# Half 1's routing and places moved behind half 0's last sorted pair, and a projection contracted over 128 rows

## The edit

The projection back takes all 128 rows of `enh` against a `w_outs` with a copy for each pair of images, zero in the other pairs' rows. `route(1)` moves from half 0's pair loop to just ahead of the expert loop, and half 1's counts, ranks, places, addresses, owners and weights into the loop's first steps, with banks of their own. No pair of half 1 is sorted before step 5; all 16 are sorted in steps 5 to 20. The first transposes of half 1 come a step earlier. The zeroing of `y_parts` moves from GpSimd to VectorE, and the third result store behind the loop's stores.

```diff
-PAST_AFTER, OWNERS_AFTER, ROUTE_AFTER = 4, 8, 7
-COUNTS_AFTER, RANKS_AFTER, PLACES_AFTER = 12, 13, 14
-UPFRONT, SORT_STEPS = 2, 19
+PAST_AFTER, OWNERS_AFTER, MEANS_AFTER = 4, 8, 6
+SORT_START, SORT_STEPS = 5, 16
+LOCAL_BANK, STEP_BANK, ADDR_BANK, OWNER_BANK = (0, 4), (1, 5), (2, 4), (3, 5)
+SIZES_AT = 8
...
-STORE_AFTER = {13: 0, 17: 1, 21: 2}
+STORE_AFTER = {13: 0, 17: 1}
...
-        w_outs = sb("w_outs", [P, P])
+        w_outs = sb("w_outs", [P, G, P])
...
-            left = HP - UPFRONT
-            return range(HP + UPFRONT + left * i // SORT_STEPS, HP + UPFRONT + left * (i + 1) // SORT_STEPS) if i < SORT_STEPS else range(0)
+            j = i - SORT_START
+            return range(HP + HP * j // SORT_STEPS, HP + HP * (j + 1) // SORT_STEPS) if 0 <= j < SORT_STEPS else range(0)
+
+        def octet_after(q):
+
+            k, i = q // NQ, q % NQ
+            if i == NQ - 2 and k + 1 < HALVES:
+                return OCTETS * (k + 1)
+            if k < HALVES and i % 2 == 0 and i < NQ - 1:
+                return OCTETS * k + i // 2 + 1
+            return None
+
+        def misc_of(k):
+
+            return bank[MISC_BANK] if k == 0 else bank[Y_BANK][:, BLK // 2:]
...
-            nc.scalar.copy(w_outs[:, :], bank[7][:, 0:P])
             for g in range(G):
                 rows = slice(2 * M * g, 2 * M * (g + 1))
+                nc.scalar.copy(w_outs[rows, g, :], bank[7][rows, 0:P])
...
-                    last = nc.tensor.matmul(bank[n % 3][:, u * P:(u + 1) * P], enh[rows, 2 * qx + qy, kt * P:(kt + 1) * P],
-                                            w_outs[rows, :], start=True, stop=True)
+                    last = nc.tensor.matmul(bank[n % 3][:, u * P:(u + 1) * P], enh[:, 2 * qx + qy, kt * P:(kt + 1) * P],
+                                            w_outs[:, g, :], start=True, stop=True)
...
+            experts = {}
             for n in range(HP):
                 if n == PAST_AFTER:
                     owners_for(0)
-                if n == COUNTS_AFTER:
-                    counts_for(1)
-                if n == RANKS_AFTER:
-                    ranks_for(1)
-                if n == PLACES_AFTER:
-                    places_for(1)
-                for a in range(2):
-                    sort_pair(n, a)
-                turn_first(n)
-            owners_for(1)
-            pe.wait_ge(mean_parts_done, 1)
-            nc.tensor.transpose(bank[0].bitcast(F16)[:, 0:P], mean_parts[:, :, :].rearrange("p a t -> p (a t)"), ident16[:, :]).then_inc(mean_rows_ps, 1)
-            for n in range(HP, HP + UPFRONT):
+                if n == MEANS_AFTER:
+                    pe.wait_ge(mean_parts_done, 1)
+                    nc.tensor.transpose(bank[0].bitcast(F16)[:, 0:P], mean_parts[:, :, :].rearrange("p a t -> p (a t)"), ident16[:, :]).then_inc(mean_rows_ps, 1)
+                if n == HP - 2:
+                    experts[0] = owners(0)
...
-            pe.wait_ge(owner_done, HALVES)
             pe.wait_ge(wsplit, 3)
-            pe.wait_ge(hott_done, HP + UPFRONT)
-            experts = {0: owners(0)}
+            pe.wait_ge(hott_done, HP)
             transpose_tokens(0)
+            counts_for(1)
             for q in range(HALVES * NQ + 1):
                 k, i = q // NQ, q % NQ
                 n = OCTETS * k + i // 2
                 if k < HALVES:
                     up(k, i, experts[n])
+                if q == 0:
+                    ranks_for(1)
+                if q == 1:
+                    places_for(1)
+                if q == 2:
+                    pe.wait_ge(misc_taken, HALVES)
+                if q == 3:
+                    owners_for(1)
...
-                if k < HALVES and i % 2 == 0 and n + 1 < HALVES * OCTETS:
-                    experts[n + 1] = owners(n + 1)
-                    pe.wait_ge(hott_done, HP + UPFRONT + sum(len(sorts_in(j)) for j in range(q)))
-                    transpose_tokens(n + 1)
+                if octet_after(q) is not None:
+                    later = octet_after(q)
+                    experts[later] = owners(later)
+                    pe.wait_ge(hott_done, HP + sum(len(sorts_in(j)) for j in range(q)))
+                    transpose_tokens(later)
...
+            nc.vector.memset(w_outs[:, :, :], 0.0)
...
-            sort_places(0)
+            group_counts(0)
+            local_places(0)
+            addresses(0)
             for n in range(HP):
                 if n == 1:
                     logits_out(1)
                 if n == 2:
                     experts_of_groups(0)
+                if n == 3:
+                    parts_of_mean()
                 if n == PAST_AFTER:
                     past_of(0)
                 if n == OWNERS_AFTER:
                     owners_of(0)
-                if n == ROUTE_AFTER:
-                    route(1)
-                one_hots(n)
-            sort_places(1)
-            past_of(1)
-            experts_of_groups(1)
-            parts_of_mean()
-            weights(1)
-            rows_of_mean()
-            owners_of(1)
-            for n in range(UPFRONT):
-                one_hots(HP + n)
-            for n in sorts_in(0):
+                    rows_of_mean()
                 one_hots(n)
             dve.wait_ge(wsplit, 3)
-            dve.wait_ge(owner_done, HALVES)
...
+            route(1)
+            group_counts(1)
             for k in range(HALVES):
                 for i in range(NQ):
                     q = NQ * k + i
...
                     if q + FETCH_AHEAD < HALVES * NQ:
                         fetch(q + FETCH_AHEAD)
                     if k == 0:
+                        if i == 0:
+                            local_places(1)
+                        if i == 1:
+                            addresses(1)
                         if i == 2:
+                            past_of(1)
+                            experts_of_groups(1)
+                            weights(1)
+                        if i == 3:
+                            owners_of(1)
                             slot_weights(0)
-                        if i == SORT_STEPS + 1:
+                        if i == SORT_START + SORT_STEPS + 1:
                             slot_weights(1)
                     else:
                         if i == 0:
                             dve.wait_ge(wloc_done, HALVES)
+                            for r in range(SORT_RING):
+                                dve.wait_ge(scattered[r], 16 * len(range(r, HALVES * HP, SORT_RING)))
+                            for r in range(SPLIT_RING):
+                                last = nc.vector.memset(y_parts[r].rearrange("g s a h c -> g (s a h c)"), 0.0)
+                            last.then_inc(parts_zero, 1)
...
-            for r in range(SORT_RING):
-                pool.wait_ge(scattered[r], 16 * len(range(r, HALVES * HP, SORT_RING)))
-            for r in range(SPLIT_RING):
-                last = nc.gpsimd.memset(y_parts[r].rearrange("g s a h c -> g (s a h c)"), 0.0)
-            last.then_inc(parts_zero, 1)
```

More of the change, by code:

```diff
@@ L275, in build @@
         local = sb("local", [P, HALVES, 2, HT])
-        addr_f = sb("addr_f", [P, HT])
+        addr_f, spare_base = sb("addr_f", [P, HT]), sb("spare_base", [P, HT])
         addr = sb("addr", [P, HALVES, HP], I32)
@@ L322, in build @@
         in_perm = sem("in_perm")
-        chosen_done, counts_ps, groups_done, sizes_ps, nblk_done, local_ps, local_done, addr_ps, addr_done = (
-            sem(n) for n in ("chosen_done", "counts_ps", "groups_done", "sizes_ps", "nblk_done", "local_ps", "local_done", "addr_ps",
+        chosen_done, counts_ps, groups_done, sizes_ps, nblk_done, local_ps, local_done, local_taken, misc_taken, addr_ps, addr_done = (
+            sem(n) for n in ("chosen_done", "counts_ps", "groups_done", "sizes_ps", "nblk_done", "local_ps", "local_done", "local_taken", "misc_taken", "addr_ps",
                              "addr_done"))
@@ L611, in _ @@
             act.wait_ge(wsplit, 3)
-            for n in range(HP + UPFRONT):
+            for n in range(HP):
                 for a in range(2):
@@ L615, in _ @@
                 hott_out(n, bank[HOTT_BANKS[n % 2]])
-                if n == COUNTS_AFTER:
-                    gap_exponential(1)
-                    load_table(ACT.Silu)
             def tokens_out(n):
@@ L667, in _ @@
             tokens_out(0)
+            gap_exponential(1)
+            load_table(ACT.Silu)
             for q in range(HALVES * NQ + 1):
@@ L678, in _ @@
                     y_out(before)
-                if k < HALVES and i % 2 == 0 and OCTETS * k + i // 2 + 1 < HALVES * OCTETS:
-                    tokens_out(OCTETS * k + i // 2 + 1)
+                if octet_after(q) is not None:
+                    tokens_out(octet_after(q))
                 for n in sorts_in(q):
@@ L768, in project_back @@
                 g, qx = n // 2, n % 2
-                rows = slice(2 * M * g, 2 * M * (g + 1))
                 pe.wait_ge(enh_done, qx + 1)
@@ L823, in window @@
```

(64 more changed lines are left out.)

## What the kernel has to compute

```python
x = x + _L0_conv_ref(_ln_c(x), w_in, w_out, bin_weights)
t = _to_tokens(x)
# _L0_ffn_ref on _ln_t(t):
probs = softmax(t @ gate_w + gate_b);  top_probs, top_idx = top_k(probs, 2)   # renormalised
h1 = einsum('bsd,edh->bseh', t, w1);   h2 = einsum('bsd,edh->bseh', t, w2)
out = t + sum_e dispatch[e] * ((silu(h1) * h2) @ w3[e])
```

## Baseline

| | before |
|---|---|
| median of 3 runs | 363.43 us (362.73 to 364.47) |
| profiled execution | 362.58 us, span 360.7 us |
| TensorE (PE) busy | 271.5 us (75%) |
| VectorE (DVE) busy | 244.0 us (68%) |
| ScalarE (ACT) busy | 208.8 us (58%) |
| GpSimd (POOL) busy | 99.4 us (28%) |
| mean granted TensorE clock | 0.815 of full speed |
| chain that ended last | PE 46%, DVE 27%, ACT 9%, issue 9%, DMA 4% |

### Its profile

One profiled execution on the slowest core, in us unless ns is written; L12 is line 12 of the kernel. 1 busy time (PEld: TensorE's weight loads), 2 busy tenths in 40 slices (PEclk: granted clock), 3 DMA queues, 4 the chain that ended last, 5 costly groups with the idle time before them and its releaser, 6 DMA issues.

```text
span 360.7 us, 8278 instructions
## 1 busy us (share of the span) xinstructions
PE 271.5 (75%) x2819; PEld 228.7 (63%) x2819; DVE 244.0 (68%) x658; ACT 208.8 (58%) x486; POOL 99.4 (28%) x96
## 2 busy tenths in 40 slices
PE   3969675857646467378999998695989789872885
PEld 3827354857234344277888988694988688862674
DVE  1972754579799987958587786631577756714795
ACT  4868844664047375347688887342666666632474
POOL 2007165231026163102222225006032220006650
PEclk9958995555765588559699999969699999995889
DMA  7996333331012021402334444325434453233541
GB/s 235 348 229 258 121 120 121 123 123 46 0 38 88 22 75 55 143 31 80 99 100 128 132 112 117 101 67 144 112 103 120 121 148 78 77 86 86 150 151 58
DMA packets 43343, 40.99 MB, mean 114 GB/s; under 512 B 26804, under 2 KB 38160, under 8 KB 42664
## 3 DMA queue, kind: packets, MB, share of 16 engines
q1 hardware_dynamic: 39976, 29.97, 28.4%
q0 software_dynamic: 3168, 10.50, 9.2%
q10 hardware_dynamic: 160, 0.01, 0.0%
HBM read 20.52 MB, written 19.95 MB: 112 GB/s over the span
## 4 chain that ended last, share of the span: by engine, by line
PE 46%; DVE 27%; ACT 9%; issue 9%; DMA 4%; another core or an unknown queue 1%; POOL 1%; DVEq 0%; SPq 0%; ACTq 0%; POOLq 0%
PE banks L990 11%; PE banks L977 6%; PE banks L1008 6%; PE banks L978 5%; DVE tok L1260 4%; PE banks L944 4%; PE banks L886 3%; PE banks L775 2%; DVE tok L1257 2%; DVE xs L1353 2%; PE banks L1000 2%; DVE ct L1067 2%; PE banks L894 1%; DVE ssq L1070 1%
## 5 line engine op out<-in xcount | busy, mean ns | idle before, releaser
L1342 DVE SCALAR_TENSOR_TENSOR power<-banks,fold 128x500 f32<-128x500 f32 (+1 forms) x50 | 33.0, 661 | 49.7 <-ACT fold L638 35.2
L1429 POOL DMA_INDIRECT sorted_x<-xs,addr x32 | 35.0, 1093 | 102.8 <-ACT xs L602 100.5
L990 PE MATMUL banks<-w_all,power 128*125 x388 | 54.3, 285 | 4.4 <-ACT filt L645 3.3
L1435 POOL DMA_INDIRECT xs<-sorted_y,back x32 | 31.7, 990 | 92.2 <-DMA sorted_y<-filt 46.8
L990 PEld LDWEIGHTS banks<-w_all,power 128*125 128x125 f32 x388 | 48.9, 198 | 6.6 <-issue 5.6
L602 ACT CAST xs<-banks 128x384 f16<-128x384 f32 x64 | 27.3, 443 | 38.3 <-PE banks L886 36.5
L653 ACT CAST xs<-xs 64x320 f16<-64x320 f32 x64 | 29.2, 456 | 32.4 <-DVE xs L1346 13.0
L1332 DVE COPY work<-w_all 128x512 uint16 (+1 forms) x194 | 39.5, 266 | 8.8 <-issue 8.5
L977 PE MATMUL banks<-shared,work 128*128 128x125 f16 x291 | 42.7, 234 | 3.5 <-ACT shared L630 2.3
L978 PE MATMUL banks<-shared,work 128*128 128x125 f16 x291 | 42.6, 233 | 0.0
L886 PE MATMUL banks<-shared,tok 128*64 128x131 f16 x320 | 25.5, 290 | 18.9 <-DVE tok L1260 18.5
(11 more groups left out here) (190 smaller groups left out, 556.9 us busy)
## 6 DMA issues: line engine op xcount, KB each, us to landing
sorted_x<-zeros SPq DMA_DIRECT2D x2, 3125.0 KB
w_raw<-sorted_x SPq DMA_DIRECT2D x24, 250.0 KB
sorted_y<-filt SPq DMA_DIRECT2D x24, 125.0 KB
sorted_y<-enh SPq DMA_DIRECT2D x24, 125.0 KB
w_raw<-in_L_ffn_w SPq DMA_DIRECT2D x5, 512.0 KB, 15.8
xs<-in_x SPq DMA_DIRECT2D x8, 256.0 KB, 4.4
out<-cen_sq SPq DMA_DIRECT2D x8, 256.0 KB
shared<-in_t_fwd SPq DMA_DIRECT2D x1, 1024.0 KB, 7.6
```

Of the source, the lines that this page charges most:

```text
L990: last = nc.tensor.matmul(y_bank(q)[0:BW, b * C:(b + 1) * C], hid[:, q % RING, b * BW:(b + 1) * BW], of_expert(experts[(q % NQ % 2) * QUAD ...
L1342: nc.vector.scalar_tensor_tensor(hid[:, q % RING, 0:w], bank[2 + q % 2][:, 0:w], HSCALE / WSCALE, gated[:, q % 2, 0:w], ALU.mult, ALU.mult ...
L1429: nc.gpsimd.indirect_dma_start(out=sorted_x[k].rearrange("(g s) c -> g (s c)", s=GRP), out_offset=bass.IndirectOffsetOnAxis(ap=addr[:, k, ...
L1435: nc.gpsimd.indirect_dma_start(out=yl[m % YL_RING].rearrange("g s c -> g (s c)"), out_offset=None, in_=sorted_y[k].rearrange("(g s) c -> g ...
```

## A guess before measuring

TensorE was taken to bound the projection and leave the loop little room; the sort, copy, scatter and load chain sets the loop's start. Sorting 3 us plus projection 3 on average gave 357.5 us, 8 times in 10 between 351 and 364.

## On the chip

Faster: a run takes 2.4% less time than it did.

| | before | after |
|---|---|---|
| median of 10 runs each | 363.67 us (360.01 to 365.52) | 354.41 us (352.51 to 357.69) |
| profiled execution, span | 362.58 us, 360.7 us | 357.54 us, 355.6 us |
| TensorE busy | 271.5 us | 273.2 us |
| VectorE busy | 244.0 us | 244.4 us |

The changed kernel takes 0.9761 of the time before (95% interval 0.9716 to 0.9806), 2.4% less. TensorE and VectorE are busy as long as before; what is gone is waiting. The profiled execution after is one of its longer ones, 3.1 us above the median, so it shows 5 us of the gain, not 9.

What follows compares the result with a forecast made beforehand.

Steps and rivals of the forecast that it cites:

- The start of the expert loop: Ahead of the expert loop: without half 1's routing and places, the first product comes near 144 us, 14 us earlier.
- the load: Before the first product: half 0's load takes 8.35 us from issue to first transpose, is put at 132 us, hides half 1's routing.
- Most is given back: In the loop: half 1's places and all 16 pairs take back most of 14 us; half 0 ends some 4 us earlier.
- the two more pairs in the loop: In the expert loop: all 16 later pairs, not 14, are sorted within it, costing nearly 3 us.
- The sorting part: Routing, places and pairs of half 1 moved: brings 3 us in all, between -1 and 8.
- The forecast's way to a slower kernel: Clock stays low in projection, TensorE waiting for places drops its clock, half 1's load waits for scatters: 366 us; slower by over 0.5%: 0.14.
- The later scatters: In the loop: half 1's last scatter is nearer to its first load, which can cost 1 to 3 us.
- The projection: TensorE bounds this stage; 128 occupied rows may raise its clock, up to 6 us at half a chance, 3 on average.
- the price ahead of it: Ahead of the projection: a bigger memset and three more ScalarE copies cost under 1 us.

## Afterwards

### Why the prediction was right: a wait that was filled, and less given back than forecast

**The main cause.** The gain comes from the sorting part of the change, and mostly from half 1's routing, which now fills a wait. These 8.5 us of VectorE stood in the way of half 0's sorted pairs (TensorE waited 8.04 us for one-hots behind it), and between those pairs and the first loaded tile TensorE has 7 us of waiting for scatter and load. Before, half 1's places and two of its pairs stood there, on the path and longer than the load. The change moves these into the loop and puts the routing into the wait. With the sorting part alone, the projection left as it was, the kernel took 353.21 us, 0.9675 of the time before; with the routing alone put back between half 0's pairs it took 362.87 us, 0.9871. The difference, 0.0196 of 366.25 us or 7.2 us (3 to 11 by the intervals, an estimate), is the larger part of the 11.9 us that the sorting part brings. With the routing back, VectorE was idle for 9.50 us in that wait, and the first product of the expert loop came at 150.6 us instead of 142.4. TensorE behind the routing, in the kernel before:

```profile
122.47 0.79 PE L886 MATMUL banks<-shared,tok 128*64 128x131 f16 x10 [8.04 <-DVE tok L1260]
```

**The start of the expert loop** was forecast near 144 us, 14 us earlier, and came at 143.39 us. Two sizes in that sum were off against each other: the load was taken to need 8.35 us from issue to the first transposes and needed 3.50, from 135.66 to 139.16 us (before, TensorE came to these transposes late, with only 2.01 us of idle time, and none of it put down to the load); and half 0's last one-hot ended at 128.5 us, not 126, with the load issued at 135.66, not 132. With the sorting part alone it ended at 127.0 us, so that 1.5 us come from the projection part.

**"Most is given back"** was the step that failed: of 14 us at the first product the forecast left 4 at the end of half 0. The direction was right: with the sorting part alone the lead fell from 15.9 us at the first product to 8.9 at the fifth, because half 1's places, addresses, weights and owners, 10 us of VectorE in the trace (12 were forecast), stand between the first products. But 7 us of 15.9 is less than half, and nothing more was lost: the lead was 10.5 us at the nineteenth product and 11.3 at the last. At the 25th product, half 0's last, it was 8.0 us, twice the 4 of the forecast; the two more pairs in the loop, put down as 3 us, can be part of the loss between the 19th and the 25th. At the 26th the lead is 12.0: that step took 1.30 us instead of 5.31, with half 1's first transposes a step earlier (the likely reason, not tried by itself). The first five steps, with no pair to sort, take up half 1's places; sorting then runs with TensorE busy 57.04 of 58 us. The sorting part was put at 3 us (-1 to 8) and brought 11.9.

The forecast's way to a slower kernel, a lower clock while TensorE waits for places, did come about in part: in the changed kernel the clock was 0.69 from 153 to 158 us and 0.50 from 158 to 164, after TensorE had been busy 3.67 and then 2.85 us of 5. It is contained in the 7 us; its own share is not measured.

**The later scatters** of half 1 were to cost 1 to 3 us. TensorE did wait for half 1's first load, 1.07 us with the sorting part alone and 1.16 us in the changed kernel:

```profile
223.50 0.99 PE L963 MATMUL banks<-ident,w_raw 100*128 100x100 f16 x10 [1.16 <-DMA w_raw<-sorted_x]
```

But the steps from the 22nd to the 26th product took 9.07 us with the sorting part alone and 9.72 before, so that on balance nothing was lost there. (In the changed kernel they took 10.87 us, at a clock of 0.68 between 220 and 236 us.) A few steps later ScalarE's copy of an expert output now waits 6.72 us and TensorE behind it 6.00, where it was 3.98 and 3.28 before; the forecast had no term for this wait, and the lead only went from 12.0 us at the 26th product to 11.3 at the last.

**The projection** was put at 3 us on average and brought nothing. That 128 occupied rows raise the clock was right: 0.79 instead of 0.50 between 64 and 72 us, and 0.50 again with the rows alone put back. But the gain, up to 6 us, was sized as if TensorE alone held the stage up. At 0.76 to 0.79 the stage from the third projected block to the logits took 22.12 us instead of 22.51. With half 1's places put ahead of the loop again and the projection as changed, the clock reached 1.00 and the stage took 18.94 us; so even the full clock gave 3.6 us, and this code did not get it each time. The executions of the changed kernel had mean clocks over the whole span of 0.822, the profiled one, to 0.864, so that its trace may show less of this gain than others had. And the price ahead of it was put under 1 us and is about 2: the third projected block began at 59.2 to 60.5 us in the four profiled executions with it and at 57.3 to 58.9 in the four without, 1.8 us apart on average. With the larger memset at the start the first matmul began at 6.05 to 7.16 us in the four, without it at 5.04 to 5.67 (the loads were issued 0.5 us later; the rest of this difference is not explained), and from the first of the ScalarE copies to the third block it is 0.5 us more. The projection change alone took 0.9994 of the time before (0.9950 to 1.0037). On top of the sorting part it seems to cost rather than gain (0.9761, 0.9716 to 0.9806, against 0.9675, 0.9635 to 0.9715), but the two were measured beside different runs of the kernel before, and the intervals all but touch.

The clock in the projection is told by the Trainium skill too (page "TensorE: Matmul & The Clock Gate", Part 1: activity releases the throttle, and the gate goes by how busy TensorE has been). By busy time alone these runs do not agree with it: the 32-row matmuls kept TensorE busy 6.87 of 8 us at a clock of 0.50, and the 128-row ones, busy 5.29 of 8 us, had 0.79; what differs between the two is the rows in use.

**The forecast as a whole** was 357.5 us (351 to 364) and faster at 0.72; it came to 354.41 us, by the sorting part alone. That the sum came so near is in part luck: the sorting part brought 8.9 us more than its 3, beyond its own range of -1 to 8, and the projection's 3 us did not come.

**Left open:** of the sorting part's 11.9 us, 7.2 are the routing. Half 1's places put ahead of the loop again gave 0.9784 against 0.9761, about 1 us and by the intervals at most 3, and a high clock in the projection may hide part of it there. The rest is not taken apart: two pairs fewer ahead of the loop, the earlier first transposes of half 1, and the moved result store were not tried by themselves; the sorting part alone with the zero fills of y_parts put back on GpSimd took 0.9721 against 0.9675, intervals overlapping, and in the trace 3.7 us of the loss lay ahead of the fills.

### What to carry to other kernels

Look for a wait that no engine's busy share shows (here 7 us between the last sorted pair and the first loaded tile) and for work on the path ahead of it that is not needed until later: put that work into the wait, and most of its length comes off (7.2 us of 8.5 here). Work moved into a loop's first steps can cost there about what it takes (0.9784 with half 1's places ahead of the loop, 0.9761 with them inside); what mattered more here is what stood in front of the wait. A faster clock for one engine is worth what that engine adds to its stage, so price the preparation (a memset ahead of the first load, copies on a busy engine: about 2 us here) against that (0.4 us at a clock of 0.79, 3.6 at 1.00), not against the engine's busy time.

### What the runs showed of the hardware

- The occupied rows of a matmul bear on the granted clock. The same kernel with 32 rows in the projection had 0.50 in all three stretches between 57 and 79 us, busy 4.76, 6.87 and 5.04 us; with 128 rows, three quarters of them zeros in the weights, it had 0.76, 0.79 and 0.76, busy 3.94, 5.29 and 4.17 us.
- With 128 rows the clock differs from one kernel to the next on the same projection code: 0.79 and 1.00 between 64 and 72 us. With 0.76, 1.00 and 0.88 in the three stretches the stage took 18.94 us, with 0.76 to 0.79 21.9 to 22.1, with 0.50 22.5.
- Some VectorE instructions beside a GpSimd fill take several times as long: a uint16 copy 1.21 us instead of 0.29 and an f32 TENSOR_SCALAR 0.95 instead of 0.20, while TENSOR_TENSORs beside the same fills kept their 0.24 to 0.27 us, but for one that ended with the TENSOR_SCALAR ahead of it (0.84). The Trainium skill has it ("SBUF — State Buffer", in the definition of the shared port pair: the pair is held for a full instruction and the loser blocks). The traces agree: the three fills take about 1.2 us each, and the copy and the TENSOR_SCALAR end within about 0.1 us of the end of the first and of the second.
